# A decoder kernel on eight cores: sequence 0 first in the front stage, new engine orders, 32 dummy turns

### Which function is being tuned?

```python
# 1: gated cumulative attention, then a SwiGLU layer
q, k, v = split(rms(x) @ w_qkv.T)
q, k = rms(q), rms(k)
w = exp(k)
y = sigmoid(q) * cumsum(w * v) / (cumsum(w) + 1e-6)
u, g = split(y @ w_swiglu.T)
x = layernorm(x + x + u * silu(g) @ w_out.T)
# 2: 8 key groups x 2 heads of self and of cross attention
ln = layer_norm(x, ln_w, ln_b)
q, k, v, qx = [fp8_round(ln / in_scale) * in_scale @ w.T * w_scale for each of the four]
kx, vx = split(ctx @ w_kv_x.T)
q, k, qx, kx = head-wise layer_norm of each
cat = concat(softmax(q @ k.T) @ v, softmax(qx @ kx.T) @ vx)
x = layernorm(x + fp8_round(cat / smooth) @ wproj.T * scales)
# 3: top-2 mixture with a low-rank change for each of 8 experts
x = layernorm(x + moe(x))
```

### Which lines change?

Layer 1's products for q, k and v run sequence by sequence over both weight chunks (before: both sequences of chunk 0, then of chunk 1). q and k of a sequence share one accumulator bank, and the two v share another. Squares, mean and root are done for k and for q by themselves. The cumulative sum of the weights and that of the weighted values are two products in place of one. 32 transposes of the identity, whose results nobody reads, stand at three places in TensorE's first microseconds. The tables and the lists of all engines are in a new order: `vx` chunk 0 comes 8th in the load order (before: 19th), the projections of `vx` and `kx` of sequence 0 stand among the gate/up blocks, three `proj` chunks are no longer split, VectorE takes 21 low halves (before: 19) and GpSimd 7 (before: 15), and 7 of 16 rounding sums go from GpSimd to VectorE. The diff, cut to its core (the rest of the lists is of the same kind):

```diff
-ORDER = [(0, 0), (1, 0), (0, 1), (2, 0), (3, 0), (1, 1), (4, 0), (5, 0), (2, 1), (3, 1), (4, 1), (6, 0), (7, 0), (5, 1), (6, 1), (7, 1)]
-CHUNKS = [("qkv", 0), ("qkv", 1), ("ug", 0), ("ug", 3), ("ug", 2), ("out", 0), ("kx", 0), ("q", 0), ("ug", 1), ("out", 1), ("k", 0),
-    ("k", 1), ("v", 0), ("q", 1), ("q", 2), ("v", 1), ("proj", 0), ("q", 3), ("vx", 0), ("q", 6), ("vx", 1), ("proj", 4), ("proj", 3),
-    ("kx", 1), ("q", 4), ("q", 5), ("proj", 1), ("w2", 1), ("proj", 2), ("proj", 7), ("q", 7), ("w1", 0), ("proj", 6), ("b1", 0), ("a2",
-    0), ("w1", 1), ("proj", 5), ("w2", 0), ("low", 0)]
-SPLIT = [("q", 0), ("k", 0), ("k", 1), ("v", 0), ("q", 1), ("q", 2), ("v", 1), ("q", 3), ("q", 4), ("q", 5), ("proj", 1), ("q", 6),
-    ("proj", 3), ("proj", 4), ("proj", 2), ("q", 7), ("proj", 5)]
-LOWS = {"dve": [("q", 0, 1), ("k", 0, 1), ("k", 0, 0), ("k", 1, 1), ("v", 0, 0), ("q", 1, 1), ("q", 2, 1), ("q", 1, 0), ("v", 1, 1),
-    ("q", 5, 1), ("q", 4, 0), ("q", 5, 0), ("q", 6, 0), ("proj", 4, 1), ("q", 6, 1), ("proj", 2, 1), ("q", 7, 0), ("q", 7, 1), ("proj",
-    5, 0)], "pool": [("q", 0, 0), ("k", 1, 0), ("v", 0, 1), ("q", 2, 0), ("v", 1, 0), ("q", 3, 1), ("q", 3, 0), ("q", 4, 1), ("proj", 1,
-    1), ("proj", 1, 0), ("proj", 4, 0), ("proj", 3, 0), ("proj", 3, 1), ("proj", 2, 0), ("proj", 5, 1)]}
...
-CAT_SUMS = {"dve": [], "pool": [0, 1, 2, 3, 4, 5, 6, 7, 8, 9, 10, 11, 12, 13, 14, 15]}
+ORDER = [(0, 0), (1, 0), (0, 1), (2, 0), (3, 0), (4, 0), (1, 1), (2, 1), (3, 1), (4, 1), (5, 0), (6, 0), (7, 0), (5, 1), (6, 1), (7, 1)]
+CHUNKS = [("qkv", 0), ("qkv", 1), ("ug", 0), ("ug", 1), ("out", 0), ("k", 0), ("ug", 2), ("vx", 0), ("q", 0), ("k", 1), ("out", 1),
+    ("kx", 0), ("v", 0), ("q", 1), ("ug", 3), ("q", 2), ("v", 1), ("q", 3), ("proj", 0), ("q", 6), ("q", 4), ("kx", 1), ("q", 7),
+    ("proj", 4), ("q", 5), ("vx", 1), ("proj", 1), ("w1", 0), ("proj", 2), ("w2", 1), ("proj", 3), ("w1", 1), ("proj", 5), ("proj", 6),
+    ("a2", 0), ("b1", 0), ("proj", 7), ("low", 0), ("w2", 0)]
+SPLIT = [("k", 0), ("q", 0), ("q", 1), ("k", 1), ("v", 0), ("q", 2), ("v", 1), ("q", 3), ("q", 4), ("proj", 2), ("q", 5), ("q", 7),
+    ("proj", 3), ("q", 6)]
+LOWS = {"dve": [("k", 0, 0), ("k", 0, 1), ("q", 1, 1), ("k", 1, 0), ("k", 1, 1), ("q", 1, 0), ("v", 0, 1), ("v", 0, 0), ("q", 2, 1),
+    ("q", 2, 0), ("v", 1, 0), ("q", 3, 1), ("q", 3, 0), ("q", 4, 0), ("q", 4, 1), ("q", 5, 0), ("q", 7, 1), ("q", 7, 0), ("q", 5, 1),
+    ("q", 6, 1), ("q", 6, 0)], "pool": [("q", 0, 1), ("q", 0, 0), ("v", 1, 1), ("proj", 3, 0), ("proj", 2, 1), ("proj", 2, 0), ("proj",
+    3, 1)]}
...
+CAT_SUMS = {"dve": [4, 8, 9, 10, 11, 13, 14], "pool": [0, 1, 2, 3, 5, 6, 7, 12, 15]}
...
         cum = whole.enter_context(nc.psum_tensor("cum", [P, SEQS, BANK], F32))
         p_last = whole.enter_context(nc.psum_tensor("p_last", [P, BANK], F32))
-        p_qkv = region[:].rearrange("p (t n) -> p t n", t=SEQS)
-        p_q, p_k, p_v = [[p_qkv[:, t, m * D:(m + 1) * D] for t in range(SEQS)] for m in range(3)]
+        p_qk = [region[:, 2 * t * BANK:(2 * t + 1) * BANK] for t in range(SEQS)]
+        p_q, p_k = [[p_qk[t][:, m * D:(m + 1) * D] for t in range(SEQS)] for m in range(2)]
+        p_v = [region[:, BANK + t * D:BANK + (t + 1) * D] for t in range(SEQS)]
...
@@ -312,6 +312,7 @@
         def split_high(act, c):
             n, s = NUMBER[c], SPLIT_NUMBER[c]
             wait_loaded(act, c)
+            act.wait_ge(vec_step, VEC_STEPS)
             if s >= SPLIT_RING:
...
@@ -463,10 +468,13 @@
                 sp.dma_start(resid[:], a["x"]).then_inc(x_loaded, 16)
                 load_weights(sp, 0)
                 load_weights(sp, 1)
+                load_weights(sp, 2)
                 sp.dma_start(ctx_in[:], a["ctx"]).then_inc(ctx_loaded, 16)
-                load_weights(sp, 2)
+                load_weights(sp, 3)
+                load_weights(sp, 4)
                 sp.dma_start(vec[:], a["vec"]).then_inc(vec_loaded, 16)
-                for n in range(3, len(CHUNKS)):
+                load_weights(sp, 5)
+                for n in range(6, len(CHUNKS)):
                     load_weights(sp, n)
                 for t in range(SEQS):
                     sp.wait_ge(z_done, t + 1)
...
@@ -479,29 +487,26 @@
                     pe.wait_ge(ctx_loaded, 16)
                     turns(pe, ("ctx",), by_channel(ctx_in))
 
-                columns_of = ((0, BANK), (BANK, 3 * D), (3 * D, 4 * D), (4 * D, 6 * D))
-
-                def qkv(pe, c, parts):
-                    for k in parts:
-                        lo, hi = columns_of[k]
-                        t = k // 2
-                        mm = pe.matmul(region[:, lo:hi], xrt[:, c, t * P:(t + 1) * P],
-                                       whole_weights("qkv", c, slice(lo - t * 3 * D, hi - t * 3 * D)),
-                                       start=c == 0 and k != 2, stop=c == DC - 1, skip_group_check=True)
-                    mm.then_inc(qkv_done, 1)
-
-                def qkv_first(pe):
-                    wait_taken(pe, ("x",))
-                    need(pe, "qkv", 0)
-                    qkv(pe, 0, range(4))
-
-                def qkv_second(pe, t):
-                    need(pe, "qkv", 1)
-                    qkv(pe, 1, (2 * t, 2 * t + 1))
-
-                def cumulate(pe, t):
+                def qkv(pe, c, t):
+                    if c == 0 and t == 0:
+                        wait_taken(pe, ("x",))
+                    need(pe, "qkv", c)
+                    rows = xrt[:, c, t * P:(t + 1) * P]
+                    pe.matmul(p_qk[t], rows, whole_weights("qkv", c, slice(0, 2 * D)), start=c == 0, stop=c == DC - 1, skip_group_check=True)
+                    pe.matmul(p_v[t], rows, whole_weights("qkv", c, slice(2 * D, 3 * D)), start=c == 0 and t == 0, stop=c == DC - 1,
+                              skip_group_check=True).then_inc(qkv_done, 1)
+
+                def cumulate_weights(pe, t):
+                    pe.wait_ge(k_exp, t + 1)
+                    if t:
+                        pe.wait_ge(y_step, 1)
+                    pe.matmul(cum[:, 0, t * D:(t + 1) * D], upto[:], w_wv[:, t, 0], start=True, stop=True).then_inc(weights_summed, 1)
+
+                def cumulate_values(pe, t):
                     pe.wait_ge(weighed, t + 1)
-                    pe.matmul(cum[:, t, :], upto[:], w_wv[:, t].rearrange("p m d -> p (m d)"), start=True, stop=True).then_inc(cum_done, 1)
+                    if t:
+                        pe.wait_ge(y_done, 1)
+                    pe.matmul(cum[:, 1, t * D:(t + 1) * D], upto[:], w_wv[:, t, 1], start=True, stop=True).then_inc(values_summed, 1)
 
                 def turn_y(pe, t):
                     pe.wait_ge(y_done, t + 1)
...
@@ -531,7 +537,7 @@
                     need(pe, "out", k // 4)
                     pe.wait_ge(hid_done, g + 1)
                     if g == 0:
-                        pe.wait_ge(weighed, SEQS)
+                        pe.wait_ge(q_exp, SEQS)
                     if k == 0:
                         wait(pe, mixed_in, t)
                     pe.matmul(p_mix[:, t, :], hid[:, g % 3, :], whole_weights("out", k // 4, slice((k % 4) * D, (k % 4 + 1) * D)),
...
+                def stay_busy(pe, count, entry):
+                    n = TURN[entry]
+                    wait(pe, turn_free[n % 2], n // 2)
+                    for _ in range(count):
+                        pe.transpose(turn[:, n % 2, 0:P], ident[:], ident[:])
+
                 pe.wait_ge(consts, 2)
+                stay_busy(pe, 10, ("x",))
                 pe.wait_ge(x_loaded, 16)
                 turns(pe, ("x",), by_channel(resid))
-                qkv_first(pe)
+                stay_busy(pe, 10, ("ctx",))
+                qkv(pe, 0, 0)
+                qkv(pe, 1, 0)
+                qkv(pe, 0, 1)
+                qkv(pe, 1, 1)
+                cumulate_weights(pe, 0)
+                stay_busy(pe, 12, ("ctx",))
+                cumulate_weights(pe, 1)
+                cumulate_values(pe, 0)
                 turn_context(pe)
-                qkv_second(pe, 0)
-                qkv_second(pe, 1)
-                cumulate(pe, 0)
-                cumulate(pe, 1)
-                project(pe, ("kx", 0, 0))
                 turn_y(pe, 0)
-                project(pe, ("kx", 0, 1))
+                cumulate_values(pe, 1)
                 gate_up(pe, 0)
                 gate_up(pe, 1)
+                project(pe, ("vx", 0, 0))
+                mix_down(pe, 0)
                 gate_up(pe, 2)
-                mix_down(pe, 0)
+                project(pe, ("vx", 0, 1))
                 gate_up(pe, 3)
                 mix_down(pe, 1)
                 gate_up(pe, 4)
+                mix_down(pe, 2)
+                gate_up(pe, 5)
+                project(pe, ("kx", 0, 1))
+                mix_down(pe, 3)
+                project(pe, ("kx", 0, 0))
+                mix_down(pe, 4)
                 turn_y(pe, 1)
-                gate_up(pe, 5)
-                mix_down(pe, 2)
                 gate_up(pe, 6)
```

(264 more changed lines are left out.)

803 lines of the change are left out of this document (330 added, 473 removed), and 14 rows, old and new, of tables (PROJECTED, TURNS).

### What does the profiler show before the change?

The page is one execution under the profiler, slowest core; times in us unless marked ns, Lnnn a source line. Parts: engine busy times, 40 slices in busy tenths (PEclk is TensorE's granted clock), DMA queues, the critical chain, the costliest instruction groups (busy, mean ns, idle before and its releaser), DMA issues.

```text
span 208.7 us, 3751 instructions; the slowest of 8 cores (203.1 to 208.7 us)
## 1 busy us (share of the span) xinstructions
PE 181.8 (87%) x1064; PEld 147.4 (71%) x1064; DVE 157.1 (75%) x418; ACT 129.1 (62%) x374; POOL 126.6 (61%) x152
## 2 busy tenths in 40 slices
PE   1787999998879968979998999998997889999991
PEld 1442599987534756857786877787976769899980
DVE  0028786558868789899999999999978896866443
ACT  4138299584396998987998898787337124333330
POOL 2211869753779699698798995888445513523221
PEclk9997998999969999999999999999999999999997
DMA  5999950300999900000009105460000000000000
GB/s 130 279 321 338 327 194 5 102 0 21 309 276 336 364 5 3 3 0 0 3 1 341 60 0 152 164 244 3 0 0 0 3 2 0 5 0 2 28 2 25
DMA packets 6356, 21.13 MB, mean 101 GB/s; under 512 B 704, under 2 KB 1088, under 8 KB 6336
## 3 DMA queue, kind: packets, MB, share of 16 engines
q1 hardware_dynamic: 6336, 20.89, 30.8%
HBM read 20.62 MB, written 0.26 MB: 100 GB/s over the span
## 4 chain that ended last, share of the span: by engine, by line
PE 38%; POOL 20%; DVE 17%; issue 11%; DMA 6%; ACT 5%; SPq 1%; POOLq 0%; DVEq 0%; ACTq 0%
PE region L525 7%; POOL head_rstd L1299 6%; PE region L553 5%; POOL fsum L1317 4%; DMA raw<-in_vx 4%; PE region L488 4%; POOL split_early_low L1307 3%; PE region L537 3%; PE region L647 3%; PE turn L349 3%; DMA raw<-in_qkv 3%; DVE catq L1659 3%; POOL probs L1311 3%; PE p_last L603 2%; POOL head_rstd L1298 2%
## 5 line engine op out<-in xcount | busy, mean ns | idle before, releaser
L1038 ACT ACTIVATE probs<-cum,negmax 128x128 f32<-128x128 f32 x64 | 22.9, 387 | 8.9 <-DVE negmax L1624 8.9
L1299 POOL TENSOR_TENSOR head_rstd<-head_rstd,half_neg 128x4 f32<-128x4 f32 x24 | 27.0, 1124 | 2.0
L1317 POOL TENSOR_TENSOR fsum<-fy,fstep 128x512 f32<-128x512 bf16 x16 | 19.2, 1202 | 14.3 <-DVE fstep L1540 14.3
L1311 POOL TENSOR_TENSOR probs<-probs,precip 128x512 f32<-128x512 f32 x16 | 17.5, 1094 | 3.7 <-DVE precip L1629 3.6
L1020 ACT ACTIVATE qn<-region,head_shift,head_rstd 128x128 f32<-128x128 f32 x48 | 18.1, 493 | 2.6 <-DVE head_shift L1590 2.6
L525 PEld LDWEIGHTS region<-yt,raw 128*128 128x128 f32 x128 | 17.4, 203 | 1.4 <-issue 0.7
L1306 POOL TENSOR_SCALAR raw<-raw,fold 128x512 f32<-128x512 f32 x8 | 13.5, 1682 | 8.0 <-ACT split_early_high L321 4.3
L525 PE MATMUL region<-yt,raw 128*128 128x128 f32 x128 | 17.8, 287 | 0.0
L1333 POOL TENSOR_TENSOR part<-act,weight 128x128 f32<-128x128 f32 x16 | 7.7, 489 | 15.3 <-ACT act L1083 13.6
L1582 DVE BATCH_NORM_STATS2 head_stats<-region 128x6 f32<-128x256 f32 x38 | 14.3, 417 | 1.5 <-PE region L553 1.5
L349 PE MATMUL turn<-ident,qn 128*128 128x128 f32 x96 | 14.0, 275 | 1.3 <-ACT qn L1020 0.8
(11 more groups left out here) (209 smaller groups left out, 547.3 us busy)
## 6 DMA issues: line engine op xcount, KB each, us to landing
raw<-in_q SPq DMA_DIRECT2D x8, 512.0 KB, 13.6
raw<-in_proj SPq DMA_DIRECT2D x8, 512.0 KB, 8.8
raw<-in_ug SPq DMA_DIRECT2D x4, 512.0 KB, 10.7
raw<-in_w SPq DMA_DIRECT2D x4, 512.0 KB, 6.0
raw<-in_out SPq DMA_DIRECT2D x2, 512.0 KB, 13.3
raw<-in_kx SPq DMA_DIRECT2D x2, 512.0 KB, 12.4
raw<-in_k SPq DMA_DIRECT2D x2, 512.0 KB, 16.7
raw<-in_v SPq DMA_DIRECT2D x2, 512.0 KB, 10.8
```

The lines of the kernel that those rows point to most:

```text
L1038: done = act.activation(probs[:, n % 2, h, :], p_score[:, h, :], ACT.Exp, bias=negmax[:, n % 2, h:h + 1], accum_out=psums[:, n % 2, h:h + 1])
L1299: pool.tensor_tensor(rstd, rstd, half_neg[:, 0:UNIT], ALU.pow).then_inc(rooted, 1)
L1311: pool.tensor_tensor(probs[:, n % 2], probs[:, n % 2], precip[:, n % 2, :].unsqueeze(2).to_broadcast([P, UNIT, P]), ALU.mult).then_inc(p_n ...
L1317: pool.tensor_tensor(csum[:, n % 2], cy[:, n % 2], cstep[:, n % 2], ALU.add).then_inc(cat_sum["pool"], 1)
```

### What were the times without the change?

| | before |
|---|---|
| time, median of 3 runs | 211.33 us (211.3 to 212.57) |
| time of the profiled execution | 210.49 us |
| its span, slowest core (all cores) | 208.7 us (203.1 to 208.7 us) |
| mean granted clock, the two dies | 0.984 and 0.970 |
| TensorE busy | 181.8 us (87%) |
| VectorE busy | 157.1 us (75%) |
| ScalarE busy | 129.1 us (62%) |
| GpSimd busy | 126.6 us (61%) |
| read from HBM | 20.62 MB, 100 GB/s over the span |

### Did it help?

Run time went down by 2.9%.

The changed kernel took 205.43 us (median of 4 runs, 204.4 to 205.7) against 211.31 us, a ratio of 0.971 (95% interval 0.966 to 0.975): 5.9 us faster. The profiled executions have spans of 203.6 and 208.7 us.

The account below looks back on a forecast made before the run. TensorE, busy 181.8 of 208.7 us, was taken to bound the kernel. Front -3.0, `vx` -2.0, unsplit projections +4.2 and less waiting -3.0 sum to -3.8 us, giving 207.5 us, range 202.5 to 213 us.

Parts of the forecast that it names:

- The dummy turns: Front: they keep TensorE running, so the first half of the q, k, v products takes 2.6 us less.
- The wait for `vx`: Chunk 0 of `vx` is loaded 11 places earlier, so TensorE's wait of 2.0 us for it goes.
- The unsplit projections: Layer 2: three `proj` chunks no longer split, 6 units of 4 heads, cost TensorE 4.2 us more.
- Less waiting in layer 2 and the tail: GpSimd loses 8 low halves and 7 sums; estimated 3 us less waiting over the whole stage and tail.
- VectorE as the way to the other side: Layer 2: if VectorE's added low halves and sums all lie on its path, no gain there, ending at 213.5 us.
- its own 3 us of the front: Total gain counted at the front, including 2.6 us from q, k, v products at the later pace.

### Why was the prediction right, and where a step of it failed?

**The main cause.** The gain needs the new front and the new lists together. Without dummy turns on either side, and each against 210.4 to 210.6 us for the kernel before: the new front with the old lists took 213.4 us, the old front with the new lists 211.3 us, both new 204.8 us. What TensorE did in each, on the slowest core of one execution: it was busy for 181.8 us and idle for 26.9 us in the kernel before; 181.3 and 29.8 us with the new front alone; 186.8 and 21.5 us with the new lists alone; 183.0 and 20.1 us with both.

So the lists take the waits away. From 80 to 170 us TensorE idles for 8.25 us before, 4.5 us with the new lists alone and 4.3 us with both. Alone they pay for it with 5.0 us of busy time, most of it the unsplit projections told of below. The new front alone handed nothing on: the old list holds a `kx` product ahead of `y`, and the first gate/up block came at 25.99 us, later than the 24.62 us of before. With both, it comes at 18.62 us (17.79 us with the dummy turns), and TensorE's products take 3.8 us less than with the lists alone, out of 5.2 us between the two spans.

The granted clock is part of that. In the traced execution of the kernel before it fell to 0.50 for some 3 us between 16 and 22 us, on all eight cores; behind the old front with the new lists it did so for 3 to 10 us, again on all eight; with both and no dummy turns, on no core in these first microseconds. Rows of the kernel before:

```profile
18.00:20.00 2.00, 1.81 (x3) 0.82 (x3) 1.97 (x4) 1.53 (x3) 0.00 (x0) 0.59 0.95 336
20.00:22.00 2.00, 2.00 (x4) 0.85 (x3) 1.93 (x4) 1.33 (x2) 0.50 (x1) 0.56 1.04 373
...
32.00:36.00 4.00, 4.00 (x25) 3.72 (x24) 2.24 (x7) 4.00 (x12) 3.92 (x3) 0.81 0.03 6
```

**The dummy turns: the step that failed.** The prediction put 2.6 us of gain on them, from the first half of the q, k, v products running at full pace. It does run at full pace: all of the products take 5.7 us instead of 7.8. But left out, the kernel took 204.77 us, a ratio of 0.972 to the kernel before, and with them 0.971 where the change was measured: no gain of theirs shows at the end, though the two ratios come from two separate measurements and about a microsecond either way would not show. Even without them `y` was turned at 17.66 us against 16.78, and the first scores came 0.4 us later. In the change's own trace TensorE then ran at a granted clock of 0.81 from 13 to 18 us and from about 25 to 37 us, where the trace without them has 1.00:

```profile
26.00:28.00 2.00, 2.00 (x14) 1.90 (x13) 1.28 (x3) 0.31 (x2) 2.00 (x2) 0.81 0.95 334
28.00:30.00 2.00, 2.00 (x12) 1.63 (x11) 0.00 (x0) 1.09 (x4) 1.26 (x1) 0.81 0.52 209
```

All eight cores of that trace have some 15 us at 0.81. But such a stretch is not the mark of dummy turns alone: the kernel before, which has none, shows one of 9 to 12 us on four of its cores (the last row above), and the old front with the new lists one of 5 to 16 us on all eight. That the 0.81 in the change's own trace comes from the dummy turns is therefore not shown.

**What the prediction did not see: the price of a denser start.** On two chips every kernel with dummy turns had four to eight of its cores at a mean clock near 0.85 in each execution, in the traces with 0.81 for most of the span: the kernel before with nothing but dummy turns added took 218.49 us against 210.64, and the changed kernel 216.68 against 210.58, its cores at a mean of 0.85 needing some 14 us more than the cores near 1.0 beside them. The kernels without dummy turns had mean clocks of 0.94 to 1.00 on all cores, there and on a third chip, but for one execution of the kernel before in which two cores fell to 0.83. The Trainium skill, in "TensorE: Matmul & The Clock Gate" (Part 1), tells of a peak-current limiter that takes a die to 13/16 of its clock once three of its cores run dense matmuls, and holds it while the load lasts. By that rule the level would be 0.8125, and the traces agree with the 0.81 held from 12 to past 170 us; they don't agree with the whole die falling, since in one execution cores 0, 1, 4 and 5 fell and 2, 3, 6 and 7, of the same two dies, did not. That the dummy turns set off the long hold is shown on one chip by the kernel before with and without them, and the other chip bears it out; why the first measurement of the same kernel was granted 0.98 stays open.

**The wait for `vx`**, a weight chunk that is now loaded 11 places earlier, was to go, 2.0 us: 0.4 us is left, and none in the trace without dummy turns. Right.

**The unsplit projections** (three chunks go to TensorE whole and no longer as a high and a low part, so 6 of the 16 units of layer 2 are projected out on whole weights) were to cost 4.2 us on TensorE. Its timeline before has a unit on whole weights and the first and last product of a unit on split ones:

```profile
155.29 1.99 PE L603 MATMUL p_last<-raw,catq 128*128 128x256 f32 x8 [0.49 <-DVE catq L1659]
...
159.35 0.41 PE L603 MATMUL p_last<-split_early_high,catq 128*128 128x256 f32 x1
...
160.31 0.28 PE L603 MATMUL p_last<-split_early_low,catq 128*128 128x256 f32 x1
```

1.99 us against 1.24 (159.35 to 160.59), so 0.75 us for each of 6 units, 4.5 us. The size holds, though the means it was worked out from (390 and 302 ns) are those of records that overlap: eight of 382 to 390 ns take 1.99 us. The Trainium skill says in "Perfetto Trace Analysis" (Identifying the Most-Contended Engine) that the busy share of matmuls is not a good measure of how close a kernel is to the roofline, as pipelined instructions look smaller in the trace. How far this kernel is from a roofline no run here shows; that the records overlap this trace does show, with 8 times 390 ns in 1.99 us. So the sum of the groups' records shows no such cost at all (32.7 us before, 31.3 after).

**Less waiting in layer 2 and the tail** was put at 3 us: it is 3.9 us from 80 to 170 us alone, and 0.6 us more behind it (equal stretches of time, in which the two kernels are not at quite the same work). With the old front these waits went as well, so they are the lists' doing. Right, and larger.

**VectorE as the way to the other side** (it takes two more low halves and seven sums while already busy 28.60 of 30 us) did not come. (The 213.5 us that the prediction gave for this case leaves out its own 3 us of the front; its terms add up to 210.5 us.) Some of its own operations got shorter as GpSimd did less. Groups of VectorE before, and after:

```profile
L1659 DVE TENSOR_TENSOR catq<-fsum,fstep 128x512 fp32r<-128x512 f32 x16 | 14.4, 898 | 0.3 <-POOL fsum L1317 0.3
...
L1639 DVE TENSOR_TENSOR fy<-cum,smooth_recip 128x512 bf16<-128x512 f32 x16 | 10.9, 679 | 0.8 <-PE cum L585 0.8
L1537 DVE TENSOR_SCALAR fstep<-fy 128x512 uint16<-128x512 uint16 x20 | 9.7, 485 | 0.7
```

```profile
L1659 DVE TENSOR_TENSOR catq<-fsum,fstep 128x512 fp32r<-128x512 f32 x16 | 11.4, 711 | 0.4 <-POOL fsum L1323 0.3
...
L1639 DVE TENSOR_TENSOR fy<-cum,smooth_recip 128x512 bf16<-128x512 f32 x16 | 10.9, 679 | 0.7 <-issue 0.4 <-PE cum L591 0.2
...
L1533 DVE TENSOR_SCALAR fstep<-fy 128x512 uint16<-128x512 uint16 x20 | 6.6, 331 | 0.7
```

The rounding, with both inputs in SBUF, went from a mean of 898 to 711 ns; the scaling that reads the accumulator (`cum`) stayed at 679. The median hardly moved, 686 and 684 ns: a few long ones make the difference, of up to 1511 ns before and 1117 ns after. With nothing but the seven sums put back on GpSimd and the dummy turns left out, the mean was 844 ns. The Trainium skill's "SBUF — State Buffer" (Who interferes with whom) says that a VectorE operation with two SBUF inputs contends with GpSimd operations that read SBUF, through a shared port; the three means agree. The exponent step, with one input in SBUF, fell as well, from 485 to 331 ns, so two SBUF inputs are not the whole account.

So 207.5 us was near 205.43 by terms that held (`vx`, projections, waits), one that gave nothing that shows (the dummy turns), and one that was left out. Without dummy turns 4.5 us less waiting and 2.0 us for `vx` against 4.5 us for the projections make 2 us, and the span is 5.6 us shorter. The rest is mostly busy time: it rose by 1.2 us only, though the projections alone add 4.5, so other products take some 3.3 us less. The clock would give as much, by an estimate from the two traces: the slowest core before had 0.50 for two stretches of 3.3 us and 0.81 for one of 9 us, the other 0.50 for one of 3.3 us. The prediction had no term for it. That this and the dummy turns' 2.6 us nearly cancel is luck.

### What carries over to other kernels?

A front that hands over earlier and a list behind it that can use it have to be changed together: each alone was slower than before here, 1.5% and 0.4%, and both gave 2.8%. Dummy products that keep TensorE at pace should be measured alone, and on more than one chip: here they bought nothing that shows and, on two chips, took the mean clock from 0.98 to 0.85 on at least half of the cores. Before calling VectorE full, look at whether its operations run longer while GpSimd is at work: taking work from GpSimd to VectorE left VectorE's busy time where it was.

### What did the runs show of the hardware that was not expected?

A granted clock of 0.81, set off by some 6 us of dummy turns in the first 15 us, stayed for some 160 us, long after the dummies were over. It came on pairs of cores: in one execution on 0 and 1, and 4 and 5, at 0.85 mean, while their neighbours had 0.99; in others on all cores, or on those of one die.

The old front, with TensorE waiting 2.02 us for the weighted values, was followed by a granted 0.50, the lower level of 1.2 GHz, from about 18 to 27.5 us on the slowest core; behind the new front, whose longest wait there was 1.53 us, it stayed at 1.00 on all eight cores. With the old lists behind the new front, where a wait of 1.88 us for `kx` came on top, two of eight cores fell to 0.50 from 20 to 23.5 us. That the waits are the cause of these falls is argued from the traces, not shown by itself.

The half pace of the first products (2.07 us against 1.02 us for the same shape later) doesn't show in the granted clock: the trace without dummy turns has 1.00 in both stretches.
